# Strassen sums of the masked h: from a stored second copy in phase 1 to VectorE in phase 2, and 15 idle products on TensorE in the lead-in

## The chip, the cores and the metric

The program runs on the eight cores of one Trainium2 chip. Each core computes 2048 of the 16384 rows of the output, with the whole weights, and no core waits for another. The time is the device time of the slowest core, in microseconds. TensorE is called PE, VectorE DVE, ScalarE ACT, GpSimd POOL and SyncE SP.

## What is computed

```python
x = x + _layernorm(_L0_attn_ref(_layernorm(x), weight, bias, decay_value))   # two decayed prefix sums per row
x = x + _layernorm(_L0_ffn_ref(_layernorm(x), w_gate, w_up, w_down))

def _L0_ffn_ref(x, w_gate, w_up, w_down):      # 2048 -> 8192 -> 2048
    h = silu(x @ w_gate) * (x @ w_up)
    h_sparse = _sparsify_2to4(h)               # of each 4 neighbours the 2 largest by size stay
    return h_sparse @ w_down
```

## The kernel before

**Lead-in, 16 tiles of 128 rows.** DVE and ACT compute the first half of the layer (y) and its normalised form v; PE transposes v into vT by products with the identity eye (transposes(i), 16 products of 128 columns a tile, of a block of 128 rows, in two halves that ACT copies to vT). The first four tiles come before any other work of PE; the rest lie in phase 1.

**Phase 1, gate and up.** 64 units (g, sp): g is one of four groups of 512 rows, sp one of 16 slices of 512 hidden columns. A unit has four slots r; a slot is 32 products of 512 columns on PE into two PSUM banks (gp, pp). ACT takes silu of gp into sg, DVE multiplies with pp into h, and after slot 3 DVE masks the whole unit (eight operations). SP stores h to hsd. Three pairs of banks are in use, so a slot on PE waits for silu and product of the slot three before it.

Also in phase 1, between the slots, 32 items k of w_down are prepared: SP loads wf[k], DVE and ACT form the seven sums and copies that Strassen's method needs (sum_w, cast_w), and ACT stores them to wdc. And in 16 items n (A_ITEMS) the sums of h: SP loads four quarters of stored h into aw (load_aw), DVE forms five sums (sum_a, lines 760 to 771), SP stores them to hcd (store_aw). There is one aw; load_aw(n) waits in SP's queue until the stores of item n-1 have landed. The last item comes behind the last unit.

**Phase 2, down.** Two blocks P of 1024 rows. Each is a matrix product with halves A(row half, hidden half) and B, done as seven products in the order M1, M7, M4, M5, M2, M3, M6. A product is four pieces; a piece n (0 to 55) is 64 products on PE, eight banks by eight chunks, from pa (4096 columns of sums of h, 1 MB) and pb (8192 columns of wdc, 2 MB). For five of the seven, pa comes from hcd; M4 and M3 need one quarter alone, from hsd. There are five buffers of each; SP issues load_pb(n) and load_pa(n) as soon as piece n-5 is done (piece_done).

At the end of a product each bank is drained: ACT copies M1, M7, M4 and M5 into the accumulators ch; DVE adds or subtracts M4, M5, M2, M3 and M6 (add), with bn_stats where a quarter is complete (stat). evacuated(P, p, i) holds bank i of the next product until that is done. final(i) normalises a tile of 128 rows on DVE, with rsqrt_z(i) and finish(i) on ACT, and adds yb, which POOL loads again from yd; POOL then stores the output. Its queue has two yb buffers, so each load waits for a final. In block 0, finals 0 to 3 stand on DVE ahead of the drains of M6, finals 4 to 7 behind them. ACT does finish(0) to finish(7) ahead of its copies for block 1.

Every engine works in the order in which the program is written. The functions that the change touches, and what calls them:

Of the kernel before, what the change touches and what calls it, by code (L numbers as in the profile page):

```python
# [214 lines left out]
def build_core():  # L215
# [17 lines left out]
    with st:  # L233
# [33 lines left out]
        def AA(name, cols, dt, off):  # L267
# [68 lines left out]
        d_wf = [sem(f"d_wf{i}") for i in range(2)]  # L336
# [3 lines left out]
        d_ws = [sem(f"d_ws{i}") for i in range(2)]  # L340
        d_aw = sem("d_aw")
        s_aw = sem("s_aw")
        d_as = sem("d_as")
# [728 lines left out]
```

## Time and profile before

| | us |
|---|---|
| median of three runs | 2725.4 (2722.88 to 2729.45) |
| the profiled execution, its own time | 2719.84 |
| its span on the slowest core (6) | 2718.3 |
| spans of the other cores | 2707.4 to 2715.3 |

The granted clock is 0.993 to 0.995 on all eight cores. The rows further down are all of core 6, and times in them are us from the start of its span. Phase 1 reaches from about 113 to 1915 us, phase 2 from there to 2707 us.
### The profile page before, as it was taken

How to read it: one execution, taken by the hardware profiler on the slowest of the kernel's cores; microseconds unless marked ns; L12 is line 12 of the kernel's file. 1: busy time of each engine (PE TensorE's matmuls, PEld its weight loads, DVE VectorE, ACT ScalarE, POOL GpSimd, SP SyncE). 2: the span in 40 equal slices, each digit the busy share in tenths (PEclk: the TensorE clock that was granted, in tenths of full speed). 3: DMA queues.
4: the chain of work that ended last, by engine and by line, in shares of the span. 5: the costliest groups of instructions: out<-in, count | busy, mean ns of one | idle time of the engine just before them, and what ended most of it. 6: DMA issues, size and time to landing. Idle time of an engine off the chain costs nothing.

```text
span 2718.3 us, 30881 instructions; the slowest of 8 cores (2707.4 to 2718.3 us)
## 1 busy us (share of the span) xinstructions
PE 2556.0 (94%) x11793; PEld 1169.8 (43%) x12032; DVE 1289.3 (47%) x1394; ACT 633.8 (23%) x860; POOL 136.2 (5%) x261
## 2 busy tenths in 40 slices
PE   0499999999999999899999999999989999999998
PEld 0244444444444444344444444444434444444443
DVE  7999889354555444545465454554200124200135
ACT  5787776211111111111111111111000001200003
POOL 1011000000000000000000000000000000000001
PEclk9999999999999999999999999999999999999999
DMA  9899767669999999999997887966798668985566
GB/s 196 166 187 201 180 140 135 149 150 231 219 233 222 223 214 227 220 228 214 237 227 163 221 203 209 230 174 183 239 303 292 229 226 283 330 296 230 232 232 217
DMA packets 128496, 590.84 MB, mean 217 GB/s; under 512 B 10208, under 2 KB 10208, under 8 KB 110944
## 3 DMA queue, kind: packets, MB, share of 16 engines
q1 hardware_dynamic: 62160, 386.98, 43.0%
q0 software_dynamic: 37008, 143.15, 32.2%
q10 hardware_dynamic: 29184, 58.72, 9.4%
q8 instruction: 98, 1.61, 0.3%
q14 instruction: 46, 0.38, 0.1%
HBM read 531.67 MB, written 167.77 MB: 257 GB/s over the span
## 4 chain that ended last, share of the span: by engine, by line
PE 78%; DMA 15%; DVE 4%; issue 2%; ACT 1%; SPq 0%; POOL 0%; DVEq 0%; ACTq 0%; POOLq 0%
PE ps L635 28%; PE ps L632 26%; PE ps L662 24%; DMA aw<-hsd 7%; DMA hcd<-ax 5%; DMA yb<-yd 1%; DMA pa<-hcd 1%; DMA bb_s<-bb 1%; DMA out<-ch 1%; DVE S L717 0%; PE ps L610 0%; DMA xt<-x 0%; DVE S L724 0%; DVE S L728 0%; DVE xt L741 0%
## 5 line engine op out<-in xcount | busy, mean ns | idle before, releaser
L635 PE MATMUL ps<-vT,wpk 128*128 128x512 bf16 x4096 | 1555.8, 380 | 9.7 <-ACT vT L966 0.8
L632 PE MATMUL ps<-vT,wpk 128*128 128x512 bf16 x3929 | 1493.3, 380 | 16.8 <-DVE h L786 16.8
L662 PE MATMUL ps<-pb,pa 128*128 128x512 bf16 x3512 | 773.3, 380 | 18.6 <-DMA pa<-hcd 11.7
L632 PEld LDWEIGHTS ps<-vT,wpk 128*128 128x128 bf16 x4096 | 400.8, 98 | 503.3 <-issue 22.6
L635 PEld LDWEIGHTS ps<-vT,wpk 128*128 128x128 bf16 x4096 | 401.1, 98 | 483.2 <-issue 3.4
L662 PEld LDWEIGHTS ps<-pb,pa 128*128 128x128 bf16 x3584 | 351.0, 98 | 440.7 <-issue 19.7
L786 DVE TENSOR_TENSOR h<-sg,ps 128x512 bf16<-128x512 f32 x256 | 175.1, 685 | 650.5 <-ACT sg L997 646.3
L997 ACT ACTIVATE sg<-ps 128x512 f32<-128x512 f32 x256 | 152.4, 596 | 1237.1 <-PE ps L635 1200.4
L818 DVE TENSOR_TENSOR ch<-ch,ps 128x512 f32<-128x512 f32 x64 | 43.8, 684 | 398.3 <-ACT ch L1026 225.6
L559 POOL DMA_DIRECT2D wpk<-gu x208 | 110.0, 534 | 1668.8 <-PE ps L635 1595.2
L1026 ACT COPY ch<-ps 128x512 f32<-128x512 f32 x64 | 36.8, 588 | 366.5 <-PE ps L662 366.5
L610 PE MATMUL ps<-eye_s,vst 128*128 128x128 bf16 x256 | 20.1, 242 | 105.7 <-ACT vst L952 105.7
L810 DVE TENSOR_TENSOR h<-h,habs 128x2048 bf16<-128x2048 bf16 x64 | 78.4, 1225 | 7.0 <-DVE habs L807 0.5
L807 DVE TENSOR_TENSOR habs<-habs,t 128x2048 bf16<-128x2048 bf16 x64 | 78.4, 1225 | 6.7
L846 DVE SCALAR_TENSOR_TENSOR ch<-ch,rz,yb 128x1024 f32<-128x1024 f32 x32 | 39.6, 1280 | 71.7 <-DMA yb<-yd 71.7
L711 DVE TENSOR_TENSOR_SCAN S<-dvc,S 128x2048 f32<-128x2048 f32 x16 | 70.8, 4424 | 1.3
L717 DVE TENSOR_TENSOR_SCAN S<-dvc,u 128x2048 f32<-128x2048 f32 x16 | 70.7, 4418 | 0.2
L764 DVE TENSOR_TENSOR aw<-aw 128x2048 bf16<-128x2048 bf16 x16 | 19.5, 1221 | 100.1 <-DMA aw<-hsd 100.1
L610 PEld LDWEIGHTS ps<-eye_s,vst 128*128 128x128 bf16 x256 | 18.2, 109 | 109.2 <-issue 106.4
L820 DVE TENSOR_TENSOR ch<-ch,ps 128x512 f32<-128x512 f32 x32 | 21.9, 684 | 88.5 <-ACT ch L1026 88.5
L1013 ACT ACTIVATE ch<-ch,nbz 128x1024 f32<-128x1024 f32 x32 | 36.7, 1148 | 98.9 <-DVE ch L846 98.1
L590 POOL DMA_DIRECT2D out<-ch x30 | 15.8, 532 | 757.2 <-ACT ch L1013 755.4
(68 smaller groups left out, 1163.9 us busy)
## 6 DMA issues: line engine op xcount, KB each, us to landing
pb<-wdc SPq DMA_DIRECT2D x56, 2048.0 KB, 10.6
wpk<-gu POOLq DMA_DIRECT2D x208, 512.0 KB, 18.3
wf<-wd SPq DMA_DIRECT2D x32, 2048.0 KB, 19.8
wdc<-wo ACTq DMA_DIRECT2D x32, 1792.0 KB, 35.5
pa<-hcd SPq DMA_DIRECT2D x40, 1024.0 KB, 12.6
hsd<-h SPq DMA_DIRECT2D x64, 512.0 KB, 13.5
aw<-hsd SPq DMA_DIRECT2D x32, 1024.0 KB, 21.0
hcd<-aw SPq DMA_DIRECT2D x16, 1536.0 KB, 25.0
```

Of the source, the lines that this page charges most:

```text
L559: p.dma_start(out=wpk[BUF[n]][:, q * HB:(q + 1) * HB], in_=gu_d[c, :, q * HB:(q + 1) * HB]).then_inc(d_wg[BUF[n]], 16)
L632: t.matmul(gp[q % 3], wp[:, 256 * k:256 * k + 128], mv, start=(k == 0), stop=(k == KT - 1), skip_group_check=True)
L635: mm = t.matmul(pp[q % 3], wp[:, 256 * k + 128:256 * k + 256], mv, start=(k == 0), stop=(k == KT - 1), skip_group_check=True)
L662: mm = t.matmul(bank[i], pa[n % NPB][:, c * G + rt * 128:c * G + rt * 128 + 128], pb[n % NPB][:, c * HD + q * 512:c * HD + q * 512 + 512], ...
L711: v.tensor_tensor_scan(S0[:, :], dvc[:, 0:1].broadcast_to([128, D]), S0[:, :], 0.0, ALU.mult, ALU.add).then_inc(s_att, 1)
L717: v.tensor_tensor_scan(S1[:, :], dvc[:, 1:2].broadcast_to([128, D]), u_[:, :], 0.0, ALU.mult, ALU.add).then_inc(s_att, 1)
L786: v.tensor_tensor(hb[:, r * G:(r + 1) * G], sg[q % 2][:, :], pp[q % 3], ALU.mult).then_inc(s_h, 1)
L807: v.tensor_tensor(h3, h3, t1[:, :].unsqueeze(1).broadcast_to([128, 4, G]), ALU.is_ge).then_inc(s_msk, 1)
L810: v.tensor_tensor(hb[:, :], hb[:, :], habs[:, :], ALU.mult).then_inc(s_hs, 1)
L818: v.tensor_tensor(c, c, bank[i], ALU.add).then_inc(s_za, 1)
L846: v.scalar_tensor_tensor(zc, zc, rz[:, i:i + 1], yb[yi][:, c * HD:(c + 1) * HD], ALU.mult, ALU.add).then_inc(s_o, 1)
L997: s.activation(sg[q % 2][:, :], gp[q % 3], AF.Silu).then_inc(s_silu, 1)
```

## The change

1. sum_a, load_aw, store_aw, A_ITEMS and the tensor hcd are gone. hsd is laid out so that each half of a quarter is one row of 8 KB.
2. In phase 2 a piece whose product needs a sum (20 of 28 in a block) is loaded as two parts of h, 1 MB each: the first into pa, the second into pc (two buffers). DVE adds or subtracts pc in place on pa (sum_h), and PE waits for that (s_pc) in place of the load. The 16 pieces of M4 and M3 are loaded as before.
3. DVE's sums stand AHEAD = 3 pieces before their use: steps(P, p, 0, 4) puts sum_h of pieces s+3 to s+6 in front of the drains of the product whose pieces are s to s+3. For M6 of block 0 and M1 of block 1 a final stands behind each sum: finals 4 to 7 move from behind M6's drains to between the sums of M1.
4. There are four pb buffers (from five), five pa, two pc. SP's order for piece n is load_pb(n), load_pa(n + 1), load_pc(n).
5. wf and wo have three buffers each, from two, and the last items of w_down come up to one unit earlier.
6. Before the transposes of tile 3, PE waits for y of that tile and makes 12 products of 512 columns into a PSUM bank that nothing reads (warm), and three more behind them.

```diff
-NPB = 5
-COMB = {M5: 0, M7: 1, M6: 2, M1: 3, M2: 4}
+AHEAD = 3
+NPB, NPA, NPS = 4, 5, 2
+PARTS = {M1: ((0, 0), (1, 1)), M7: ((0, 1), (1, 1)), M4: ((1, 1), None),
+         M5: ((0, 0), (0, 1)), M2: ((1, 0), (1, 1)), M3: ((0, 0), None),
+         M6: ((1, 0), (0, 0))}
+SUMMED = [n for n in range(NP * NPC) if PARTS[n % NPC // NS][1]]
+SUM_N = {n: c for c, n in enumerate(SUMMED)}
...
+            def load_pc(n):
+                c = SUM_N[n]
+                b = c % NPS
+                if c >= NPS:
+                    y.wait_ge(s_pc, c - NPS + 1)
+                else:
+                    y.wait_ge(s_gu, LAST[[NL - 5, NL - 3][c]] + 1)
+                y.dma_start(out=pc[b][:, :], in_=part(n, 1)).then_inc(d_pc[b], 16)
...
             for n in range(NPB, NP * NPC):
                 load_pb(n)
-                load_pa(n)
+                if n + 1 < NP * NPC:
+                    load_pa(n + 1)
+                if n in SUM_N:
+                    load_pc(n)
...
+            def warm(n):
+                for _ in range(n):
+                    t.matmul(gp[0], eye[:, :], w1b[:, 0:512], start=True, stop=True,
+                             skip_group_check=True)
...
+                        if i == 3:
+                            t.wait_ge(d_cg, 32)
+                            t.wait_ge(s_y, 2 * i + 1)
+                            warm(12)
                         transposes(i)
+                        if i == 3:
+                            warm(3)
...
-                        t.wait_ge(d_pa[n % NPB], 16 * (n // NPB + 1))
+                        if n in SUM_N:
+                            t.wait_ge(s_pc, SUM_N[n] + 1)
+                        else:
+                            t.wait_ge(d_pa[n % NPA], 16 * (n // NPA + 1))
...
+            def sum_h(n):
+                if n not in SUM_N:
+                    return
+                c = SUM_N[n]
+                a, b = pa[n % NPA][:, :], pc[c % NPS][:, :]
+                v.wait_ge(d_pa[n % NPA], 16 * (n // NPA + 1))
+                v.wait_ge(d_pc[c % NPS], 16 * (c // NPS + 1))
+                if n % NPC // NS in (M7, M6):
+                    v.tensor_tensor(a, a, b, ALU.subtract).then_inc(s_pc, 1)
+                else:
+                    v.tensor_tensor(a, a, b, ALU.add).then_inc(s_pc, 1)
...
-            sum_a(NA - 1)
+            for n in range(AHEAD):
+                sum_h(n)
...
+            def steps(P, p, k0, k1, tiles=()):
+                for sc in range(k0, k1):
+                    sum_h(P * NPC + p * NS + sc + AHEAD)
+                    if sc < len(tiles):
+                        final(tiles[sc])
...
             for P in range(NP):
                 z0 = 8 * PRODS * P
+                steps(P, M1, 0, 4, range(8 * P - 4, 8 * P) if P else ())
+                steps(P, M7, 0, 4)
+                steps(P, M4, 0, 4)
                 for i in range(8):
                     v.wait_ge(s_zc, zc_n(P, M4, i))
                     add(P, i, 0, 0, ALU.add)
+                steps(P, M5, 0, 4)
...
+                steps(P, M3, 0, 4)
...
-                for rt in range(4):
-                    final(8 * P + rt)
+                steps(P, M6, 0, 4, range(8 * P, 8 * P + 4))
```

**VectorE from the last unit to the drains of M4, block 0.** Before, with the end of the last unit's sum_a (aw, ax) and then the first drains (ch are the accumulators, ps the banks):

```order
L767 TENSOR_TENSOR aw_79<-aw_79 128x2048 [waits s_aw]
L769 TENSOR_TENSOR aw_79<-aw_79 128x2048 [waits s_aw]
L771 TENSOR_TENSOR aw_79<-aw_79 128x2048 [waits s_aw]
L818 TENSOR_TENSOR ch4_99<-ch4_99,ps0 128x512 [waits s_zc]
L818 TENSOR_TENSOR ch4_99<-ch4_99,ps1 128x512 [waits s_zc]
L818 TENSOR_TENSOR ch5_100<-ch5_100,ps4 128x512 [waits s_zc]
L818 TENSOR_TENSOR ch5_100<-ch5_100,ps5 128x512 [waits s_zc]
```

Now, the last sums of M7 (subtractions, L755), those of pieces 12, 13 and 14 (M5), and then the same drains:

```order
L755 TENSOR_TENSOR pa0_81<-pa0_81,pc1_87 128x4096 [waits d_pa0,d_pc1]
L755 TENSOR_TENSOR pa1_82<-pa1_82,pc0_86 128x4096 [waits d_pa1,d_pc0]
L755 TENSOR_TENSOR pa2_83<-pa2_83,pc1_87 128x4096 [waits d_pa2,d_pc1]
L757 TENSOR_TENSOR pa2_83<-pa2_83,pc0_86 128x4096 [waits d_pa2,d_pc0]
L757 TENSOR_TENSOR pa3_84<-pa3_84,pc1_87 128x4096 [waits d_pa3,d_pc1]
L757 TENSOR_TENSOR pa4_85<-pa4_85,pc0_86 128x4096 [waits d_pa4,d_pc0]
L803 TENSOR_TENSOR ch4_100<-ch4_100,ps0 128x512 [waits s_zc]
L803 TENSOR_TENSOR ch4_100<-ch4_100,ps1 128x512 [waits s_zc]
L803 TENSOR_TENSOR ch5_101<-ch5_101,ps4 128x512 [waits s_zc]
```

The sums of the three pieces ahead stand between the last drained product and M4's drains, each with its waits for two loads; before, DVE had nothing there to wait for but the banks.

**VectorE ahead of the drains of M6, block 0.** Before, the last two of finals 0 to 3, then the drains:

```order
L834 BN_AGGR mvz<-st6z 128x2 [waits s_zs]
L841 SCALAR_TENSOR_TENSOR nbz<-mvz,rz,ncs 128x1 [waits s_rz]
L846 SCALAR_TENSOR_TENSOR ch6_101<-ch6_101,rz,yb0_91 128x1024 [waits d_yb0]
L846 SCALAR_TENSOR_TENSOR ch14_109<-ch14_109,rz,yb0_91 128x1024
L834 BN_AGGR mvz<-st6z 128x2 [waits s_zs]
L841 SCALAR_TENSOR_TENSOR nbz<-mvz,rz,ncs 128x1 [waits s_rz]
L846 SCALAR_TENSOR_TENSOR ch7_102<-ch7_102,rz,yb1_92 128x1024 [waits d_yb1]
L846 SCALAR_TENSOR_TENSOR ch15_110<-ch15_110,rz,yb1_92 128x1024
L818 TENSOR_TENSOR ch0_95<-ch0_95,ps0 128x512 [waits s_z,s_za]
```

Now, final 1, the sum of piece 29, final 2, the sum of piece 30, final 3:

```order
L831 SCALAR_TENSOR_TENSOR ch5_101<-ch5_101,rz,yb1_93 128x1024 [waits d_yb1]
L831 SCALAR_TENSOR_TENSOR ch13_109<-ch13_109,rz,yb1_93 128x1024
L757 TENSOR_TENSOR pa4_85<-pa4_85,pc1_87 128x4096 [waits d_pa4,d_pc1]
L819 BN_AGGR mvz<-st6z 128x2 [waits s_zs]
L826 SCALAR_TENSOR_TENSOR nbz<-mvz,rz,ncs 128x1 [waits s_rz]
L831 SCALAR_TENSOR_TENSOR ch6_102<-ch6_102,rz,yb0_92 128x1024 [waits d_yb0]
L831 SCALAR_TENSOR_TENSOR ch14_110<-ch14_110,rz,yb0_92 128x1024
L757 TENSOR_TENSOR pa0_81<-pa0_81,pc0_86 128x4096 [waits d_pa0,d_pc0]
L819 BN_AGGR mvz<-st6z 128x2 [waits s_zs]
L826 SCALAR_TENSOR_TENSOR nbz<-mvz,rz,ncs 128x1 [waits s_rz]
L831 SCALAR_TENSOR_TENSOR ch7_103<-ch7_103,rz,yb1_93 128x1024 [waits d_yb1]
L831 SCALAR_TENSOR_TENSOR ch15_111<-ch15_111,rz,yb1_93 128x1024
```

The drains of M6 follow behind the last row, so final 3 is behind sum 30. Between the drains of M6 and those of block 1's M4 the same pattern stands with sums 31 to 34 and finals 4 to 7.

**SyncE's queue in a run of summed pieces.** Before, two loads a piece (hcd is the tensor of stored sums):

```order
L466 DMA pb3_89<-wdc 128x8192 [waits s_z]
L487 DMA pa3_84<-hcd 128x2x2048 [waits s_z,d_as]
L466 DMA pb4_90<-wdc 128x8192 [waits s_b]
L487 DMA pa4_85<-hcd 128x2x2048 [waits s_b,d_as]
L466 DMA pb0_86<-wdc 128x8192 [waits s_b]
L487 DMA pa0_81<-hcd 128x2x2048 [waits s_b,d_as]
```

Now, three:

```order
L431 DMA pb0_88<-wdc 128x8192 [waits s_b]
L450 DMA pa2_83<-hsd 128x4096 [waits s_b]
L459 DMA pc0_86<-hsd 128x4096 [waits s_pc]
L431 DMA pb1_89<-wdc 128x8192 [waits s_b]
L450 DMA pa3_84<-hsd 128x4096 [waits s_b]
L459 DMA pc1_87<-hsd 128x4096 [waits s_pc]
```

The pc load is the last of each three, and it waits for a sum (s_pc) as well; the pb load ahead of it waits for the end of the piece four before it (s_b, or s_z for the last piece of a product).

## Rows read from the trace of the kernel before

**Rows 1.** Page: span, busy time by engine; a costly group (busy, mean ns | idle).
```profile
span 2718.3 us, 30881 instructions; the slowest of 8 cores (2707.4 to 2718.3 us)
PE 2556.0 (94%) x11793; PEld 1169.8 (43%) x12032; DVE 1289.3 (47%) x1394; ACT 633.8 (23%) x860; POOL 136.2 (5%) x261
...
L1013 ACT ACTIVATE ch<-ch,nbz 128x1024 f32<-128x1024 f32 x32 | 36.7, 1148 | 98.9 <-DVE ch L846 98.1
```

**Rows 2.** Waits of PE after 112 us: waited for, us in total, times, longest.
```profile
PE ps L632 <- DVE h L786: 16.8, 3, 10.3
PE ps L662 <- DMA pa<-hcd: 11.7, 1, 11.7
PE ps L662 <- ACT ch L1026: 3.2, 2, 3.0
```

**Rows 3.** Stretches behind four waits of PE: length, busy (count), granted clock, DMA share, GB/s.
```profile
1137.00:1143.00 6.00, 5.78 (x16) 0.58 1.01 247
1312.00:1317.00 5.00, 5.00 (x14) 0.59 1.00 290
1996.00:2002.00 6.00, 6.00 (x22) 0.77 0.98 285
2374.00:2379.00 5.00, 4.78 (x16) 0.66 0.97 300
```

**Rows 4.** Timeline of DVE in phase 1: start, length, line, operation, [idle before <- releaser].
```profile
1129.64 1.22 DVE L764 TENSOR_TENSOR aw<-aw 128x2048 bf16<-128x2048 bf16 x1 [22.39 <-DMA aw<-hsd]
```

**Rows 5.** End of phase 1 on DVE (timeline), then line L662 on PE.
```profile
1915.88 0.69 DVE L786 TENSOR_TENSOR h<-sg,ps 128x512 bf16<-128x512 f32 x1 [6.22 <-ACT sg L997]
...
1921.59 1.23 DVE L810 TENSOR_TENSOR h<-h,habs 128x2048 bf16<-128x2048 bf16 x1
...
L662 PE MATMUL ps<-pb,pa x3512: 377/379/635, 1914.9 to 2706.3; 128*128 128x512 bf16 x196
```

**Rows 6.** Issues of SP's queue around 2370 us (timeline).
```profile
2356.64 0.32 SPq L466 DMA_DIRECT2D pb<-wdc  x1
2357.11 0.37 SPq L487 DMA_DIRECT2D pa<-hcd  x1
2370.45 0.32 SPq L466 DMA_DIRECT2D pb<-wdc  x1
...
2389.08 0.32 SPq L466 DMA_DIRECT2D pb<-wdc  x1
```

**Rows 7.** DMA issues, 2100 to 2240 us: count, KB each, median us to landing.
```profile
pb<-wdc SPq DMA_DIRECT2D x10, 2048.0 KB, 10.4
pa<-hcd SPq DMA_DIRECT2D x6, 1024.0 KB, 12.5
```

**Rows 8.** DMA, 2290 to 2370 us: queues (packets, MB, share of 16 engines), an issue.
```profile
q1 hardware_dynamic: 2113, 15.91, 62.4%
q0 software_dynamic: 2098, 10.27, 36.9%
...
pa<-hcd SPq DMA_DIRECT2D x5, 1024.0 KB, 29.9
```

**Rows 9.** DMA issues, 2440 to 2640 us.
```profile
pa<-hcd SPq DMA_DIRECT2D x11, 1024.0 KB, 10.5
```

**Rows 10.** Timeline of DVE: a final, and the first drain after four of them.
```profile
2261.63 0.26 DVE L834 BATCH_NORM_AGGREGATE mvz<-st6z 128x2 f32<-128x24 f32 x1
...
2264.10 2.47 DVE L846 SCALAR_TENSOR_TENSOR ch<-ch,rz,yb 128x1024 f32<-128x1024 f32 x2
...
2303.21 0.69 DVE L818 TENSOR_TENSOR ch<-ch,ps 128x512 f32<-128x512 f32 x1 [0.35 <-PE ps L662]
```

**Rows 11.** Timeline of PE at the end of the lead-in.
```profile
111.28 1.87 PE L610 MATMUL ps<-eye_s,vst 128*128 128x128 bf16 x16 [13.97 <-ACT vst L952]
113.93 0.63 PE L635 MATMUL ps<-vT,wpk 128*128 128x512 bf16 x1 [0.78 <-ACT vT L966]
```

**Rows 12.** Timeline of DVE: the write of y of tile 3.
```profile
102.83 2.35 DVE L741 SCALAR_TENSOR_TENSOR xt<-S,ra,xt 128x2048 f32<-128x2048 f32 x1 [1.21 <-ACT ra L934]
```

More of the change, by code:

```diff
@@ L335, in build_core @@
         d_hs = [sem(f"d_hs{i}") for i in range(3)]
-        d_wf = [sem(f"d_wf{i}") for i in range(2)]
+        d_wf = [sem(f"d_wf{i}") for i in range(3)]
         s_wv = sem("s_wv")
@@ L339, in build_core @@
         s_wb = sem("s_wb")
[L340 to L343, printed above, removed]
+        d_ws = [sem(f"d_ws{i}") for i in range(3)]
         d_pb = [sem(f"d_pb{i}") for i in range(NPB)]
-        d_pa = [sem(f"d_pa{i}") for i in range(NPB)]
+        d_pa = [sem(f"d_pa{i}") for i in range(NPA)]
+        d_pc = [sem(f"d_pc{i}") for i in range(NPS)]
+        s_pc = sem("s_pc")
         d_yb = [sem(f"d_yb{i}") for i in range(4)]
@@ L418, in store_h @@
                 y.wait_ge(s_hs, u + 1)
-                y.dma_start(out=hs_d[g, sp, :, :],
+                o = 4 * G * (sp // 2 % 2)
+                y.dma_start(out=hs_d[g, sp % 2, sp // 4, :, o:o + 4 * G],
                             in_=h[u % 3][:, :]).then_inc(d_hs[u % 3], 16)
@@ L457, in load_pb @@
                     piece_done(y, n - NPB)
-                elif n < 4:
+                else:
                     y.wait_ge(s_gu, 4 * (UAT[n, NSP - 1] + 1))
-                else:
-                    y.wait_ge(s_gu, NSLOT)
                 if n < NS:
-                    for i in range(2):
-                        y.wait_ge(d_ws[i], 16 * 4 * (sc + 1))
+                    for k in range(max(8 * (sc + 1) - 3, 0), 8 * (sc + 1)):
+                        y.wait_ge(d_ws[k % 3], 16 * (k // 3 + 1))
@@ L466, in load_pb, with part @@
                 y.dma_start(out=pb[b][:, :],
                             in_=wdc_d[WSLOT[p], sc, :, :]).then_inc(d_pb[b], 16)
+            def part(n, j):
+                P, p, sc = n // NPC, n % NPC // NS, n % NS
+                a, half = PARTS[p][j]
+                if P == 0 and p == M1:
+                    hs_stored(y, d_hs, UAT[1, 4 * sc + 3])
+                return hs_d[2 * P + a, half, sc, :, :]
             def load_pa(n):
-                P, p, sc = n // NPC, n % NPC // NS, n % NS
@@ L576, in load_y @@
                 if b >= 2:
[L577 removed]
+                    piece_done(p, NP * NPC - NPB)
                 elif i >= 2:
@@ L780, in _ @@
                         sum_w(W_AT[u])
-                    if r == 2 and u in A_AT:
-                        sum_a(A_AT[u])
                     v.wait_ge(s_silu, q + 1)
@@ L859, in _ @@
                     stat(P, 0, 0, i, za_n(P, M5, i))
+                steps(P, M2, 0, 4)
                 for i in range(8):
@@ L879, in _ @@
                         final(8 * P + 4 + i // 2)
-                if P < NP - 1:
-                    for rt in range(4):
-                        final(8 * P + 4 + rt)
         @block.scalar
@@ L1014, in finish @@
                                  bias=nbz[:, i:i + 1]).then_inc(s_oa, 1)
-            for i in range(2):
-                s.wait_ge(d_ws[i], 16 * NWI // 2)
+            for k in range(NWI - 3, NWI):
+                s.wait_ge(d_ws[k % 3], 16 * (k // 3 + 1))
             for P in range(NP):
```

125 lines of the change are left out of this document (35 added, 90 removed).

## The prediction

> **What bounds the kernel now.** I read the page first: TensorE (PE) is busy 2556.0 of 2718.3 us [rows 1], so only what lies between its products can be won, and every new gap on it is paid in full. Next its waits, from the first gate product on: 16.8 us for DVE's h in three places (phase 1), 11.7 us for a pa load at the start of the second phase, 3.2 us for ScalarE's copy out of PSUM [rows 2]. A wait costs more than itself, since TensorE comes back at its lower clock. One minus the granted clock, times the stretch, gives what is lost: 0.42 x 6 = 2.5 us behind the wait of 10.3 us, 0.41 x 5 = 2.1 behind the second of the three, 0.23 x 6 = 1.4 behind the 11.7, 0.34 x 5 = 1.7 behind the 3.2 [rows 3]. What DVE waited for in phase 1 is aw: 22.39 us in one place, ahead of sum_a [rows 4]. Elsewhere phase 2 runs at one pace, 13.81 us a piece (2356.64 to 2370.45), except for one piece of 18.63 us, so that gap costs 4.8 with its clock [rows 6].
>
> I count pieces n = 0 to 55 (two blocks P of seven products of four pieces) and write T(n) for the end of piece n on TensorE. load_pb(n) of before is issued at T(n-5), so the issue at 2370.45 is T(31), and that gap lies in piece 32, the first of M7 in block 1.
>
> **Phase 1: what goes.** All of sum_a, its 32 loads and 48 stores go, and with them the only thing that made DVE late. The three waits go: -16.8, and their clock: -2.5 - 2.1 (behind the third, the shortest, the clock stayed up). That is -21.4 on core 6. The load of wf has three buffers in place of two and waits for the same store as before, so I cost it at nothing: its cover is some four units of 27.6 us. Nothing else in [rows 2] stands ready to take the place, so the gain is real; but the cores end at 2707.4 to 2718.3 us [rows 1], and one that waited less there gains less.
>
> **The 15 products.** Twelve wait for y of tile 3, which is written by 102.83 + 2.35 = 105.2 [rows 12], 6.1 us ahead of the transposes at 111.28 [rows 11]. A product takes 13.81/64 = 0.216 us at the full clock and 0.43 at half of it, so twelve take 5.2 at most and fit. Three more fall into TensorE's 0.78 us wait for the copy of vT [rows 11]. Won: the slow clock of the first gate products (0.63 us long, against 0.38 later) and half of eight transposes, at most 1.0 us; lost, if the clock doesn't rise, at most 0.5. I take -0.5.
>
> **Start of phase 2.** Before, piece 0 needed nothing from DVE. Now it waits for sum_h(0), which stands behind the mask of the last unit. TensorE's first product of phase 2 starts at 1914.9, DVE's last mask operation ends at 1921.59 + 1.23 = 1922.8 [rows 5]: 7.9 us. A sum of 128x4096 bf16 is twice one of 128x2048, 1.22 us [rows 4]: 2.4 us at most. With 0.1 for semaphores TensorE waits 10.4 us, and 1.4 to 2.5 for the clock; I take 1.4, as behind the 11.7. Against it stand the 11.7 + 1.4 of before, whose cause (loads queued behind the last aw chain) is gone. Net -1.3: one wait takes the place of the other.
>
> **The joints between products.** This term decides. DVE works strictly in written order, and steps() puts four sums ahead of each product's drains, the last of them three pieces ahead of its own use: for product pieces s to s+3 that is sum_h(s+6). Its third load, pc(s+6), is issued only at T(s+2), behind pb(s+6), whose buffer is piece s+2's. The drains behind it have to be done, bank 0 first, by T(s+3), since evacuated() holds the next product for them. So between T(s+2) and T(s+3), 13.81 us, there must fit: three loads (4.2 MB), a sum, an add.
> In before 3.1 MB are issued at this point. The pa load, issued 0.47 us behind pb [rows 6], lands 12.5 us later in block 0 [rows 7] and 10.5 in block 1 [rows 9]. One MB more costs from 2.6 us (what pa adds behind pb: 12.5 + 0.5 - 10.4) to 3.2 us (1.05 MB at the 26.2 MB in 80 us that went with all engines in use [rows 8]). So pc lands at T + 15.6 to 16.2 in block 0, 13.6 to 14.2 in block 1; I take 15.9 and 13.8. Then 2.4 for the sum, 0.69 for the add [rows 10] and 0.2 for semaphores: 19.2 and 17.1 us, against 13.81. TensorE waits 5.4 and 3.3 us, plus 2.1 and 1.7 for the clock: 7.5 and 5.0.
> Where: behind M4 (sum 14), M5 (18) and M3 (26), in both blocks, six joints. Behind M2 the fourth sum would be M3's, which has none; behind M1 and M7 nothing on DVE is waited for in block 0. Sum: 3 x 7.5 + 3 x 5.0 = +37.5.
> The Trainium skill ("DMA: Bandwidth & Descriptors", Specifications) puts what HBM gives one core at about 358 GB/s; 4.2 MB per 13.81 us are 304 GB/s, so by that figure no queue would build in a run of summed pieces. [Rows 7] agree as far as they go, with landings that stay at 12.5 us for 228 GB/s.
>
> **The join of the blocks.** Two places are worse, since final() stands between the sums. A final takes 4.9 us (2261.63 to 2264.10 + 2.47) [rows 10]. M6 of block 0: sum 27, final 0, sum 28, final 1, sum 29, final 2, sum 30, final 3, then the drains. Before, the four finals started at T(23) and the drains at 2303.21, just when the bank was ready [rows 10]. Now final 3 follows sum 30, whose pc is issued at T(26). Alone it lands at +15.9. But outputs and y loads share the engines here: in such a stretch SP's queue moved 15.91 MB in 80 us, 199 GB/s, beside 10.27 MB of GpSimd's, and pa landed after 29.9 us [rows 8]. The worst for pc is then 29.9 + 0.5 + 1.05 MB at 199 GB/s (5.3) = 35.7. I take 26, the middle, as the outputs now start a piece later and with less backlog. 26 + 2.4 + 4.9 + 0.9 = 34.2, less 13.8: a wait of 20.4 us, clock 2.5: +22.9 (from 12.8 to 32.6).
> Piece 32: M7 needs ScalarE's copies of M1, which in ScalarE's order stand behind finish(7), thus behind final 7, thus behind sum 34, whose pc is issued at T(30). 26 + 2.4 + 4.9 + 1.15 (ScalarE's finish [rows 1]) + 0.6 (its copy, put at DVE's add) + 0.2 = 35.2, less 13.8 is 21.4, clock 2.5; the 4.8 of before go off: +19.1 (from 9.0 to 28.8).
> The finals 8 to 11 start one piece later; four of them at 4.9 and the y loads still end about with TensorE: +1.5 (0 to 4).
>
> **Sum.** -21.4 - 0.5 - 1.3 + 37.5 + 22.9 + 19.1 + 1.5 = +57.8 us. The profiled execution took 2719.8 us, so 2777.6 on its base; the median of the runs is 5.6 us above it (2725.4), and I put the difference on that: 2783.2, 2783.
>
> **Rivals.**
> Contention stays small. The finals are spaced by sums now, so GpSimd's queue is half empty and pc lands near 15.9 at the join too. Then 12.8 + 9.0 in place of 42.0: 2763; with every joint as in block 1 (5.0) 2755. For it: cores differ, and block 1 has 10.5 us. Against it: 304 GB/s of loads plus 2.1 MB a tile is more than the 327 GB/s of [rows 8].
> Contention is worse. Four MB a piece at 199 GB/s take 21 us, so from piece 27 to 35 the backlog grows by 7 us a piece, and it spreads to the joints: 32.6 + 28.8, joints one us longer and a tail of 4: about 2812.
> The loads come in time, and it ends on the other side. The point is 13.8 - 2.4 - 0.9 = 10.5 us from a piece's end to the landing of pc. Below it the joints cost nothing, and the join is left with a final: 10.5 + 2.4 + 4.9 + 0.9 - 13.8 = 4.9 and 2 of clock; for piece 32 6 + 2 - 4.8. Sum -21.4 - 0.5 - 1.3 + 6.9 + 3.2 = -13.1: 2712. Against it: 10.5 is what three MB took where it was fastest [rows 9].
> Loads a little slower than that, pc at T + 11.6: joints of 1.1 us, at which I put no clock, as behind the shortest wait of phase 1 (6.6 in all), 8.0 and 4.3 at the join: -4.3, 2721, no change. By the fit in the Trainium skill ("DMA: Bandwidth & Descriptors", Anatomy of one DMA) a transfer takes 2.0 us plus its bytes at 436 GB/s, for 4.2 MB 11.6 us. The rows speak against it: 3.1 MB would take 9.2 us by it and took 13.0.
> That the change doesn't do what it says I see no room for: the order of DVE's instructions is as told.
>
> **How the numbers follow.** Forecast (2768 to 2800) 0.62; small contention (2753 to 2767) 0.16; worse contention (2800 and up) 0.13; in time 0.04; a little slower 0.05, of which a fifth ends a little below the bound. The two middle cases need 2753 to 2812 with their bounds, and I leave the last tenth out: 2752 to 2812. A difference of 0.2% (5.5 us) is about what a measurement here tells from none. Slower 0.91, same 0.04, faster 0.05.
>
> **What would show it.** In the profile after: no wait of the gate products for DVE's h in phase 1, and phase 2 starting some 21 us earlier; one wait of about 10 us at its first product; six waits of the down products for DVE's drains, 3 to 6 us, each with DVE waiting for pc just before; two of about 20 us at the join of the blocks, one for DVE, one for ScalarE's copy. It is wrong if pc lands within 11 us of a piece's end, or if phase 1 finds another wait in place of aw.

## The result, and the profile after

| | kernel before | changed kernel |
|---|---|---|
| median of the runs | 2725.4 us | 2793.1 us |
| ratio of the means, with its 95% interval | | 1.0241 (1.022 to 1.0263) |
| profiled execution, its own time | 2719.8 us | 2787.6 us |
| slowest core of it, span | core 6, 2718.3 us | core 1, 2786.1 us |
| core 6 of it, span | 2718.3 us | 2777.8 us |
| core 1 of it, span | 2712.1 us | 2786.1 us |

The changed kernel is slower by 2.4%. The prediction was 2783 (2752 to 2812) and slower at 0.91. In some executions the cores of one die show a lower granted clock and the time is some per cent longer; those are left out of all times and ratios here. Ratios below are to the kernel before, run on the same chip in the same series; its median was 2728 us there in the first series and 2721 in the two later ones, so ratios are compared across series, not times.

TensorE's waits on core 1, from the lead-in to the end, by releaser (sum, count, longest):

```profile
PE ps L645 <- DVE ch L803: 38.7, 5, 22.5
PE ps L645 <- ACT ch L1020: 22.2, 1, 22.2
PE ps L645 <- DVE pa L757: 10.2, 1, 10.2
PE ps L645 <- DVE ch L805: 8.1, 2, 4.7
```

This answers to [rows 2]. No wait for DVE's h is left in phase 1 (L615, L618), and none for a load in phase 2. In their place stand nine waits of the down products (L645). The timeline of TensorE on core 1 puts them in order (start, busy time, instructions; in brackets the idle time before):

```profile
1906.51 168.19 PE L645 MATMUL ps<-pb,pa 128*128 128x512 bf16 x768 [10.24 <-DVE pa L757]
2079.28 58.33 PE L645 MATMUL ps<-pb,pa 128*128 128x512 bf16 x256 [4.59 <-DVE ch L803]
2142.29 112.80 PE L645 MATMUL ps<-pb,pa 128*128 128x512 bf16 x512 [4.68 <-DVE ch L805]
2259.19 57.10 PE L645 MATMUL ps<-pb,pa 128*128 128x512 bf16 x256 [4.10 <-DVE ch L803]
2338.75 58.29 PE L645 MATMUL ps<-pb,pa 128*128 128x512 bf16 x256 [22.47 <-DVE ch L803]
2419.28 112.55 PE L645 MATMUL ps<-pb,pa 128*128 128x512 bf16 x512 [22.23 <-ACT ch L1020]
2535.92 57.01 PE L645 MATMUL ps<-pb,pa 128*128 128x512 bf16 x256 [4.09 <-DVE ch L803]
2596.36 112.35 PE L645 MATMUL ps<-pb,pa 128*128 128x512 bf16 x512 [3.44 <-DVE ch L805]
2712.14 57.10 PE L645 MATMUL ps<-pb,pa 128*128 128x512 bf16 x256 [3.43 <-DVE ch L803]
```

What the clock took behind each wait is in the windows view of core 1, ten microseconds from the restart on (window, its length, PE busy and count, granted clock, DMA share, GB/s); one minus the clock, times ten, is the loss:

```profile
1906.50:1916.50 10.00, 9.99 (x36) 0.77 0.97 270
2079.30:2089.30 10.00, 10.00 (x33) 0.70 0.89 329
2142.30:2152.30 10.00, 10.00 (x37) 0.78 0.88 323
2259.20:2269.20 10.00, 10.00 (x39) 0.83 0.91 342
2338.80:2348.80 10.00, 10.00 (x34) 0.71 0.97 323
2419.30:2429.30 10.00, 10.00 (x38) 0.81 0.97 347
2535.90:2545.90 10.00, 9.98 (x39) 0.84 0.78 326
2596.40:2606.40 10.00, 10.00 (x39) 0.83 0.84 356
2712.20:2722.20 10.00, 10.00 (x39) 0.83 0.57 241
```

Start 10.2 + 2.3 = 12.5 us; six joints 24.3 + 11.9 = 36.2; the two places at the join of the blocks 22.5 + 2.9 and 22.2 + 1.9 = 49.5. Together 98.2 us on core 1.

One more loss lies far ahead of these, and no wait stands before it. In phase 1, from about 131 to 147 us, the granted clock of cores 0 to 3 was 0.81, while TensorE was busy throughout; cores 4 to 7 had 1.00. Core 1, then core 6:

```profile
132.00:146.00 14.00, 14.00 (x55) 0.81 1.01 190
132.00:146.00 14.00, 13.95 (x66) 1.00 1.05 192
```

On core 1 the clock is 0.94 over the 50 us from 120 to 170, so 3.0 us are lost. No other profiled execution has it at this place, and what caused it is open.

One joint, the first, on SP's queue and on VectorE of core 1:

```profile
2060.95 0.32 SPq L431 DMA_DIRECT2D pb<-wdc  x1
2061.36 0.38 SPq L450 DMA_DIRECT2D pa<-hsd  x1
2061.84 0.38 SPq L459 DMA_DIRECT2D pc<-hsd  x1
```

```profile
2076.24 2.29 DVE L757 TENSOR_TENSOR pa<-pa,pc 128x4096 bf16<-128x4096 bf16 x1 [11.22 <-DMA pc<-hsd]
2078.45 4.86 DVE L803 TENSOR_TENSOR ch<-ch,ps 128x512 f32<-128x512 f32 x8
```

pc is issued 0.9 us behind pb and lands 14.4 us later, the sum takes 2.29, the first drain 0.68, and TensorE is back at 2079.28, 18.3 us behind pb's issue where a piece takes 13.8. In the page the two lines of the sums are new; neither is costly, but VectorE waits 541 us for pc ahead of them:

```profile
L757 DVE TENSOR_TENSOR pa<-pa,pc 128x4096 bf16<-128x4096 bf16 x24 | 54.9, 2290 | 347.1 <-DMA pc<-hsd 347.1
L755 DVE TENSOR_TENSOR pa<-pa,pc 128x4096 bf16<-128x4096 bf16 x16 | 36.7, 2291 | 193.6 <-DMA pc<-hsd 193.6
```

Ahead of piece 28 VectorE of core 1 does sum 30, final step 3, then the drains; its pc was issued at 2303.88 and landed after 28.3 us:

```profile
2332.15 2.29 DVE L757 TENSOR_TENSOR pa<-pa,pc 128x4096 bf16<-128x4096 bf16 x1 [12.15 <-DMA pc<-hsd]
2334.36 0.26 DVE L819 BATCH_NORM_AGGREGATE mvz<-st6z 128x2 f32<-128x24 f32 x1
2335.40 0.22 DVE L826 SCALAR_TENSOR_TENSOR nbz<-mvz,rz,ncs 128x1 f32<-128x1 f32 x1 [0.79 <-ACT rz L1000]
2335.54 2.47 DVE L831 SCALAR_TENSOR_TENSOR ch<-ch,rz,yb 128x1024 f32<-128x1024 f32 x2
2337.93 0.68 DVE L803 TENSOR_TENSOR ch<-ch,ps 128x512 f32<-128x512 f32 x1
```

Ahead of piece 32 it is sum 34, final step 7 and ScalarE's finish, with ScalarE's copy of M1 behind it; TensorE is back at 2419.28:

```profile
2411.56 2.29 DVE L755 TENSOR_TENSOR pa<-pa,pc 128x4096 bf16<-128x4096 bf16 x1 [12.66 <-DMA pc<-hsd]
...
2416.32 2.34 ACT L1007 ACTIVATE ch<-ch,nbz 128x1024 f32<-128x1024 f32 x2 [1.61 <-DVE ch L831]
2418.57 3.98 ACT L1020 COPY ch<-ps 128x512 f32<-128x512 f32 x8
```

The lead-in of core 1 on TensorE, which answers to [rows 11]:

```profile
105.99 4.16 PE L588 MATMUL ps<-w1b_s,eye_s 128*128 128x512 bf16 x12 [7.75 <-DVE ncs L730]
111.95 1.05 PE L581 MATMUL ps<-eye_s,vst 128*128 128x128 bf16 x16 [1.80 <-ACT vst L946]
112.84 0.81 PE L588 MATMUL ps<-w1b_s,eye_s 128*128 128x512 bf16 x3
113.81 0.38 PE L615 MATMUL ps<-vT,wpk 128*128 128x512 bf16 x1 [0.16 <-ACT vT L960]
```

The transposes take 1.05 us where they took 1.87, and the first gate product already runs at 0.38.

The tail, VectorE of core 1 (this answers to the last drains of block 1):

```profile
2742.51 2.48 DVE L831 SCALAR_TENSOR_TENSOR ch<-ch,rz,yb 128x1024 f32<-128x1024 f32 x2 [7.49 <-DMA yb<-yd]
...
2748.10 2.48 DVE L831 SCALAR_TENSOR_TENSOR ch<-ch,rz,yb 128x1024 f32<-128x1024 f32 x2 [1.07 <-DMA yb<-yd]
2750.50 0.68 DVE L803 TENSOR_TENSOR ch<-ch,ps 128x512 f32<-128x512 f32 x1
```

The last drains begin at 2750.50 with no wait for TensorE: final step 11 is late for y. The span ends 16.9 us behind TensorE's last product (2769.2); on core 6 of before it was 11.6.

### The profile page after: what moved, and what is told of

The parts are those of the page before. It is cut to its first block, busy times and chain, and to the rows that moved or that the text cites. A ratio compares the mean times of both kernels' runs of the same rounds, so it can differ in the third digit from the quotient of the medians.

```text
span 2786.1 us, 31038 instructions; the slowest of 8 cores (2774.2 to 2786.1 us)
## 1 busy us (share of the span) xinstructions
PE 2587.1 (93%) x12047; PEld 1174.6 (42%) x12047; DVE 1279.9 (46%) x1354; ACT 634.6 (23%) x860; POOL 136.2 (5%) x261
## 3 DMA queue, kind: packets, MB, share of 16 engines
q1 hardware_dynamic: 41040, 353.43, 36.2%
## 4 chain that ended last, share of the span: by engine, by line
PE 79%; DMA 7%; DVE 6%; issue 4%; ACT 3%; SPq 0%; DVEq 0%; ACTq 0%; POOL 0%; POOLq 0%
PE ps L615 28%; PE ps L618 28%; PE ps L645 22%; DMA pc<-hsd 5%; DMA xt<-x 1%; ACT junk L890 1%; DVE S L703 1%; DMA yb<-yd 1%; DVE S L714 1%; DVE S L710 1%; DVE S L697 1%; DVE xt L727 1%; DVE S L691 0%; DMA yd<-xt 0%; DVE ch L803 0%
## 5 line engine op out<-in xcount | busy, mean ns | idle before, releaser
L615 PE MATMUL ps<-vT,wpk 128*128 128x512 bf16 x4096 | 1554.0, 379 | 0.2 <-ACT vT L960 0.2
L618 PE MATMUL ps<-vT,wpk 128*128 128x512 bf16 x4096 | 1554.0, 379 | 0.0
L645 PE MATMUL ps<-pb,pa 128*128 128x512 bf16 x3584 | 793.7, 385 | 79.3 <-DVE ch L803 38.7
L615 PEld LDWEIGHTS ps<-vT,wpk 128*128 128x128 bf16 x4096 | 401.1, 98 | 483.3 <-issue 4.9
L618 PEld LDWEIGHTS ps<-vT,wpk 128*128 128x128 bf16 x4096 | 401.1, 98 | 482.8 <-issue 4.5
L645 PEld LDWEIGHTS ps<-pb,pa 128*128 128x128 bf16 x3584 | 354.5, 99 | 518.5 <-issue 108.4
L757 DVE TENSOR_TENSOR pa<-pa,pc 128x4096 bf16<-128x4096 bf16 x24 | 54.9, 2290 | 347.1 <-DMA pc<-hsd 347.1
L755 DVE TENSOR_TENSOR pa<-pa,pc 128x4096 bf16<-128x4096 bf16 x16 | 36.7, 2291 | 193.6 <-DMA pc<-hsd 193.6
L803 DVE TENSOR_TENSOR ch<-ch,ps 128x512 f32<-128x512 f32 x64 | 41.9, 673 | 64.4 <-PE ps L645 64.4
L774 DVE TENSOR_SCALAR habs<-h 128x2048 uint16<-128x2048 uint16 x64 | 44.4, 694 | 7.1 <-DVE h L770 0.5
## 6 DMA issues: line engine op xcount, KB each, us to landing
wdc<-wo ACTq DMA_DIRECT2D x32, 1792.0 KB, 23.1
pa<-hsd SPq DMA_DIRECT2D x56, 1024.0 KB, 11.7
hsd<-h SPq DMA_DIRECT2D x64, 512.0 KB, 10.2
xt<-x SPq DMA_DIRECT2D x16, 1024.0 KB, 12.5
```

The source lines that it names most:

```text
L615: t.matmul(gp[q % 3], wp[:, 256 * k:256 * k + 128], mv, start=(k == 0), stop=(k == KT - 1), skip_group_check=True)
L618: mm = t.matmul(pp[q % 3], wp[:, 256 * k + 128:256 * k + 256], mv, start=(k == 0), stop=(k == KT - 1), skip_group_check=True)
L645: mm = t.matmul(bank[i], pa[n % NPA][:, c * G + rt * 128:c * G + rt * 128 + 128], pb[n % NPB][:, c * HD + q * 512:c * HD + q * 512 + 512], ...
L757: v.tensor_tensor(a, a, b, ALU.add).then_inc(s_pc, 1)
L774: v.tensor_scalar(habs.bitcast(U16)[:, :], hb.bitcast(U16)[:, :], 0x7FFF, None, ALU.bitwise_and).then_inc(s_msk, 1)
```

## The experiments

The theory: everything lost in phase 2 comes from VectorE doing each sum three pieces ahead in written order, with a final step or drains behind it, while its pc is loaded last. The rival: phase 2 now reads 304 GB/s and is simply short of bandwidth, so the waits only move.

**1. Sums two ahead.** `AHEAD = 3` becomes `AHEAD = 2`; same loads, same sums.

```diff
-AHEAD = 3
+AHEAD = 2
```

> The changed kernel with AHEAD = 2 in place of 3: the last sum ahead of a product's drains is then sum_h(s+5), whose third load is issued one piece (13.8 us) earlier. Theory (drains held in DVE's order behind a sum whose pc is issued only at T(s+2)): the six joint waits of 3.4 to 4.7 us vanish, and with them their clock; the wait in front of piece 28 falls from 22.5 to about 5 us, the one in front of piece 32 from 22 to about 15; the wait of 10.2 us at the start of the phase stays. About 59 us less than the changed kernel: 2734 (2722 to 2750). Rival (the waits come from the traffic itself, 4.2 MB a piece and four pb buffers): the same loads in the same order, so no change, 2785 to 2795.

Measured: 2734.4 us, ratio 1.0024 (1.001 to 1.0039). TensorE on core 2:

```profile
1904.33 389.23 PE L645 MATMUL ps<-pb,pa 128*128 128x512 bf16 x1792 [10.24 <-DVE pa L757]
2303.39 57.86 PE L645 MATMUL ps<-pb,pa 128*128 128x512 bf16 x256 [9.83 <-DVE ch L803]
2385.42 334.07 PE L645 MATMUL ps<-pb,pa 128*128 128x512 bf16 x1536 [24.18 <-ACT ch L1020]
```

All six joints are gone, in both blocks, with no byte fewer to load: the rival falls for them. One number takes back 2.2 of the 2.4%. The join keeps 9.8 and 24.2 us, where about 5 and 15 were expected. So the time came out as expected though this part did not: other terms made up for it, among them the tail, which is 13.3 us on core 2 where core 1 of the changed kernel has 16.9. What holds piece 32 is taken up in experiments 5, 6 and 9.

**2. pc issued first.** Sums three ahead again; in SP's loop pc goes ahead of pb and pa.

```diff
             for n in range(NPB, NP * NPC):
+                if n in SUM_N:
+                    load_pc(n)
                 load_pb(n)
                 if n + 1 < NP * NPC:
                     load_pa(n + 1)
-                if n in SUM_N:
-                    load_pc(n)
```

> The changed kernel (AHEAD = 3) with SP's order for piece n turned to load_pc(n), load_pb(n), load_pa(n + 1): pc no longer stands behind pb, which waits for the end of the piece four before. Theory: pc(n) is issued one piece earlier, so the same waits go as with AHEAD = 2: 2734 (2722 to 2750). Rival (how far ahead DVE sums is what counts, not when the load is issued): joints stay at 3.4 to 4.7 us, 2785 to 2795.

Measured: 2732.4 us, ratio 1.0021 (1.001 to 1.0033); on core 1 waits of 10.2, 9.3 and 24.0 us and no other. The same cure from the other side: pc(n) now follows pb(n-1) and not pb(n), so it goes out one piece earlier. It still stands behind a wait for the end of a piece, but of the piece before.

**3. Final steps apart from the sums.** At the join, four final steps together ahead of four sums, as before the change.

```diff
-                steps(P, M1, 0, 4, range(8 * P - 4, 8 * P) if P else ())
+                if P:
+                    for rt in range(4):
+                        final(8 * P - 4 + rt)
+                steps(P, M1, 0, 4)
...
-                steps(P, M6, 0, 4, range(8 * P, 8 * P + 4))
+                for rt in range(4):
+                    final(8 * P + rt)
+                steps(P, M6, 0, 4)
```

> The changed kernel with its finals where they were before: 0 to 3 ahead of the sums of M6, 4 to 7 ahead of the sums of M1 in block 1. Theory: the six joints stay; at the join the sums now stand behind four finals paced by their y loads, so PE waits for sum 27 and sum 31 (about 11 us each) as well as for the drains in front of piece 28 (about 10), and nothing is won: 2795 (2783 to 2808). Rival (the finals between the sums alone make the two long waits): these fall to the 5 us of the kernel before, 2750 to 2760.

Measured: 2801.4 us, ratio 1.0277 (1.0252 to 1.0302). On core 5 TensorE waits at pieces 27 and 31 for the sum itself (17.3 and 16.9 us, L755 and L757), 12.1 at piece 28 and 10.7 at piece 54; the joints stay. The wait ahead of piece 32 is gone. The waits at 27 and 31 were expected at about 11, the one at piece 54 not at all. Moving the final steps out from between the sums wins nothing: grouped, they hold the sums up.

**4. A short sum.** The sum works on 256 of its 4096 columns; the other columns of pa stay unsummed. Loads and order are unchanged.

```diff
-                a, b = pa[n % NPA][:, :], pc[c % NPS][:, :]
+                a, b = pa[n % NPA][:, 0:256], pc[c % NPS][:, 0:256]
```

> The changed kernel with sum_h on 256 of the 4096 columns, so the rest of pa stays unsummed; all loads and waits are as they were. It tells what of a joint is the sum and what the loads. Theory: the sum is 2.1 us of each chain from T(s+2) to the first drain, so each joint wait falls by 2.1 us to 1.3 to 2.6, the start by 2.1, the long waits by 2 each plus what the backlog gives: about 25 us less, 2768 (2758 to 2776). Rival (DVE's own time hides beside PE's as its low busy share says): 2788 to 2795.

Measured: 2769.5 us, ratio 1.016 (1.0136 to 1.0184). The sum falls from 2.29 to 0.29 us. On core 1 the six joints fall from 24.3 to 13.3 us, single ones by 0.2 to 3.1; the mean of the eight cores falls from 24.3 to 14.3, 1.7 a joint, most of the sum's 2.0. So a joint is load plus sum plus drain in series, and the load is the larger part. At the join it is otherwise, and there the expectation missed: 21.5 and 25.3 remain on core 1, and the eight cores' means are 20.5 and 22.8 where they were 20.8 and 22.8. On core 1 pc now landed 29.5 and 32.2 us behind its issue, not 28.3 and 27.3: the loads took back what the sum gave.

**5. Both cures together.** Edits 1 and 2.

> The changed kernel with both edits of the first two runs together: VectorE sums two pieces ahead instead of three, and each second tile pc is issued ahead of the loads of pb and pa for the same turn. Each edit alone took away all six joint waits of about 5 us, and left the start (10.2 us) and two long waits: piece 28 (9.8 and 9.3 us) and piece 32 (24.2 and 24.0 us). Theory: these two are what is left of the same chain, a sum that waits for its pc with a final step and the drains queued behind it, so issuing pc earlier for a sum that is taken later shortens both: piece 28 under 2 us, piece 32 about 10 to 12 us, and a time of 2716 (2708 to 2724) where the kernel before has 2728. Rival: the two waits are set by the final steps and their loads of y alone; then they stay at 9 and 24 us and the time stays at 2734.

Measured: 2720.7 us, ratio 0.9984 (0.9953 to 1.0016). Half of it came: piece 28 waits 2.1 us on core 5, but piece 32 still 23.7. VectorE there:

```profile
2356.00 2.29 DVE L755 TENSOR_TENSOR pa<-pa,pc 128x4096 bf16<-128x4096 bf16 x1 [3.14 <-DMA pc<-hsd]
2358.21 0.26 DVE L819 BATCH_NORM_AGGREGATE mvz<-st6z 128x2 f32<-128x24 f32 x1
2359.25 0.22 DVE L826 SCALAR_TENSOR_TENSOR nbz<-mvz,rz,ncs 128x1 f32<-128x1 f32 x1 [0.79 <-ACT rz L1000]
2369.86 2.48 DVE L831 SCALAR_TENSOR_TENSOR ch<-ch,rz,yb 128x1024 f32<-128x1024 f32 x2 [10.40 <-DMA yb<-yd]
```

The wait for pc has shrunk to 3 us and one for y of 10 has come up behind it. At piece 32 my theory of the sums is incomplete.

**6. Final step ahead of the sum,** on top of 5.

```diff
                 for sc in range(k0, k1):
-                    sum_h(P * NPC + p * NS + sc + AHEAD)
                     if sc < len(tiles):
                         final(tiles[sc])
+                    sum_h(P * NPC + p * NS + sc + AHEAD)
```

> The kernel of the run before it (sums two ahead, pc issued first), and in the steps that hold a final step and a sum, VectorE does the final step first and then the sum, where it did the sum first. Theory: at the last such step ahead of piece 28 and of piece 32, the final step starts as soon as the one before has ended and its y has landed and no longer waits for a pc; ScalarE is through with the tile before piece 27 or 31 ends, so the wait at 28 is gone and that at 32 is under 5 us. Time 2710 (2702 to 2719). Rival: y lands as late as pc did (in the kernel before it was waited for 12 us at each final step), so the wait at 32 stays at 10 us or more, sums come later behind it, and the time is that of the run before it or above, 2716 to 2724.

Measured: 2720.2 us, ratio 0.9988 (0.9963 to 1.0013): nothing. Piece 32 waits 22.8 us on core 5; of the four final steps ahead of it the first waits 3.3 us for y, the others 13.1 to 14.6. The rival holds: y, on POOL's queue, is as late as pc was. y for tile 7 is issued at 2334.23 and used at 2369.07, 34.8 us.

**7. The first sum in phase 1,** on top of 6.

```diff
+                    if u == NU - 1 and r == 2:
+                        sum_h(0)
                     v.wait_ge(s_silu, q + 1)
...
-            for n in range(AHEAD):
+            for n in range(1, AHEAD):
                 sum_h(n)
...
+            load_pc(2)
             store_h(NU - 1)
             load_pb(3)
-            load_pc(2)
```

> The kernel of the run before it, with the sum for piece 0 done inside the last unit of phase 1, ahead of its third product on VectorE, where it stood behind the last mask, and with the load of the third pc ahead of the store of the last h on SP's queue. Theory: of the 10.2 us that TensorE waits at the start of phase 2, 7.8 are the last masks with the sum's 2.3 behind them; VectorE has 6.2 us idle between two products of the last unit, so the early sum costs phase 1 nothing, and what is left at the start is under 1 us. The gain is 9 to 11 us with the clock's loss behind the wait: 2700 (2693 to 2709). Rival: the wait moves to piece 1 or 2, whose sums still stand behind the mask and whose second tiles land some 13 us after their issue; it comes back there in full, and the time is within 2 us of the run before it.

Measured: 2707.6 us, ratio 0.993 (0.9894 to 0.9967), and 12.6 us under 6 in the same series: the start wait of 10.2 us is gone with its 2.3 of clock, and came back nowhere. On core 1 what is left are 2.2 us at piece 28 and 21.3 at piece 32.

**8. The 15 products alone,** in the kernel before.

> The kernel before with nothing but the 15 products without use around the last transposes of the lead-in; phase 2 is the old one. The prediction put them at -0.5 us. In the profile of the changed kernel the sixteen last transposes take 1.05 us where they took 1.87, and the first products behind them run at once at 0.38 us a pair of columns' group where the first eight or so ran at 0.58 to 0.63. Theory: 0.8 us at the transposes and 0.5 to 1 behind them, less what the three products between cost: -1.0 us, 2726.5 where before has 2727.5, and inside the interval of a measurement. Rival: the products steal what they give (they wait for the same operands), and the difference is 0 or +0.5.

Measured: ratio 0.9993 (0.9963 to 1.0023). On core 2, the slowest of the profiled execution, the tenth gate product begins 3.8 us behind the start of the transposes, where it was 6.1 in before. So 2.3 us are won from the transposes on. Against the start of the span the gain on this core is 1.4 (116.18 against 117.54), as its transposes began 0.9 later; such starts differ by as much between the cores of one execution. Neither can be seen in the time. On this core TensorE waits 17.8 us for DVE's h later in phase 1, where it was 14.8, so the gain may be taken back in before's wait for aw; but on core 6 that wait is 10.1 against 16.8, and the cores differ by more than the gain. Where the gain goes stays open.

**9. y issued first,** on top of 7: the fastest version.

```diff
                 t = i % 4
+                if i + 2 < NT - 2:
+                    load_y(i + 2)
                 p.wait_ge(s_oa, 2 * (i + 1))
...
-                if i + 2 < NT - 2:
-                    load_y(i + 2)
```

> The fastest kernel so far (sums two ahead, pc first, final step ahead of the sum, first sum in phase 1), with one edit on POOL's queue: y for row tile i+2 is loaded as soon as VectorE is through with y of tile i, ahead of the two stores of output i, where it was issued behind them. In the run without it VectorE waits 12 to 15 us for y at each of the final steps 3, 5, 6 and 7, the load is issued some 4.6 us after VectorE's last use of the buffer and lands 15 to 18 us after its issue, and TensorE waits 20 to 22 us at piece 32 for a copy that is queued on ScalarE behind the last finish. Theory: the spacing of the final steps is set by y, so with y issued 4.6 us earlier, and its bytes ahead of the 1 MB of output, each wait falls by 5 to 9 us, the last finish ends 10 to 20 us earlier, and the wait at piece 32 falls to 5 us (0 to 12): 2694 (2688 to 2702) against 2708 for the kernel without it. Rival: the queue gets a share of the bandwidth only, the output stores then run at the same time as pb, and the wait stays at 15 us or more: 2703 to 2709.

Measured: 2694.0 us, ratio 0.99 (0.9881 to 0.992), 1% under the kernel before. TensorE on core 6, from 1860 us to the end, has two waits:

```profile
2347.35 44.34 PE L645 MATMUL ps<-pb,pa 128*128 128x512 bf16 x192 [11.38 <-ACT ch L1022]
2391.97 290.24 PE L645 MATMUL ps<-pb,pa 128*128 128x512 bf16 x1344 [0.28 <-DMA pb<-wdc]
```

The time is the expected one (2694), the way to it is not quite. Piece 32 came down to 11.4, not 5, and VectorE still waits 13 to 14 us for y at the last three steps:

```profile
2304.41 2.48 DVE L833 SCALAR_TENSOR_TENSOR ch<-ch,rz,yb 128x1024 f32<-128x1024 f32 x2 [14.16 <-DMA yb<-yd]
...
2323.22 2.48 DVE L833 SCALAR_TENSOR_TENSOR ch<-ch,rz,yb 128x1024 f32<-128x1024 f32 x2 [12.95 <-DMA yb<-yd]
...
2343.01 2.48 DVE L833 SCALAR_TENSOR_TENSOR ch<-ch,rz,yb 128x1024 f32<-128x1024 f32 x2 [13.94 <-DMA yb<-yd]
```

They follow each other at 19 to 20 us, in which POOL's queue moves 2.1 MB (y and output): 106 GB/s, beside SP's loads. Both queues moved as many packets here: from 2265 to 2345 us SP's 1804 with 17.67 MB, POOL's 1806 with 8.68 MB. SP's packets were twice as large, and so was its share; before the change it was the same, 2113 and 2098 packets [rows 8]. The chain of final steps began earlier, it doesn't run faster; y for tile 7 was issued at 2307.44 and used at 2343.01.

**10. y first in the changed kernel.** The same edit, alone.

> The changed kernel with that one edit on POOL's queue alone. In it VectorE waits for pc and not for y in front of the two long waits (pieces 28 and 32, 22.5 and 22.2 us). Theory: in the changed kernel the sums set the pace of the final steps, so earlier y takes nothing from either wait: 2793 where the changed kernel has 2793 (2789 to 2796), and the two waits stay within 2 us. Rival: y is the limit there too, and each wait falls by 5 us or more: 2775 to 2785.

Measured: ratio 1.023 (1.021 to 1.025), which can't be told from 1.0241. The two long waits are 22.4 and 23.1 us on core 6, where it had 20.7 and 22.8: earlier y takes nothing from them, so there the sums' pc was the limit. But the span now ends 11.6 us behind TensorE's last product, and not 17.3 on that core, so the tail was y.

**11. The first sum in phase 1 in the changed kernel.** The edit of 7, alone.

> The changed kernel with one edit: the sum for piece 0 stands inside the last unit of phase 1 and the load of the third pc ahead of the store of the last h. Theory: the start wait of 10.2 us (and the low clock behind it) goes and nothing else does, since the six joints and the two long waits come from sums taken three ahead later on: 2781 (2778 to 2785) where the changed kernel has 2793. Rival: phase 2 is paced by its loads, and an earlier start only makes the next waits longer: 2789 to 2793.

Measured: ratio 1.0199 (1.0175 to 1.0224). The difference to 1.0241 times 2722 is 11.4 us, against 12 expected, at the edge of what the two intervals tell. On core 5 the start wait is gone and the other eight stand (3.2 to 6.1, 22.2 and 23.2 us).

## Why the prediction was right, and where it was off

By its steps, the predicted figure beside that of the trace:

| step | predicted | core 6 | core 1 |
|---|---|---|---|
| phase 1 and the 15 products | -21.9 | -23.0 | -16.6 |
| start, joints, join | +78.2 | +76.8 | +85.4 |
| tail | +1.5 | +5.7 | +5.2 |
| sum | +57.8 | +59.5 | +74.0 |

- **Phase 1.** The three waits for h and their clock went, and no wait took their place. Core 1 won 6.4 us less than core 6. Of that 3.2 are that it had less of these waits before (13.6 us against 16.8), and 3.0 are the stretch at a clock of 0.81. Right for the core it was worked out on.
- **The 15 products** were put at -0.5. Experiment 8 can't tell that from nothing. Where their gain can be read it was put too small: 2.3 us from the transposes on, as some nine gate products had run at half the clock and not a few.
- **Start of phase 2.** 10.4 us predicted, 10.24 measured; the clock 2.3, not 1.4, as I took the row behind a wait for a load and not the upper bound of 2.5. Experiments 7 and 11 show it as a cause. The 11.7 us that went against it are booked here, but stood some 69 us on, ahead of piece 5; the sum is the same.
- **Joints.** Six, at the places named. Predicted 37.5, measured 24.3 + 11.9 = 36.2 on core 1. The first block's waits came out at 4.1 to 4.7 and not 5.4 (pc at T + 15.4 instead of 15.9), block 1 at 3.4 to 4.1 against 3.3. Experiments 1, 2 and 4 show each of the three parts in the chain: the place of the sum, the place of pc in the queue, the sum's length.
- **Join.** Waits of 20.4 and 21.4 predicted, 22.5 and 22.2 measured, since pc lands 29.7 us behind T(26) and 28.3 behind T(30) instead of 26; the final step, 3.7 us and not 4.9, took part of that back. The range had it, but the 26 was a choice, the middle between an undisturbed landing and the worst, and no row showed it: that it came within 4 us is in part luck. The row of pa's 29.9 us was nearer. That ScalarE's copy behind the last finish is the releaser of piece 32 was right, that sums are its only cause was half the story: with the sums cured, y held it (experiments 5, 6 and 9).
- **Tail.** Mis-sized: +1.5 was put on four final steps that "end about with TensorE"; it was 5 to 6, because y for step 11 lands late, as experiment 10 shows.
- **What the 10 us between 2783 and 2793 are.** On core 6, from whose rows the sum was made, the steps add to 57.8 and the trace has 59.5. But the time is that of the slowest core, and core 6 was the slowest before because it had waited most. Of the eight cores it grew least; the mean grew by 68.3 us. Core 1 was 6.2 us faster than core 6 before: it had waited less in phase 1 and for loads and copies in phase 2 (10.3 + 0.3 us against 11.7 + 3.2). It lost 74.0, of which 3.0 are the stretch at 0.81. Between the slowest cores lie 67.8 us. The prediction named this ("one that waited less there gains less") and didn't price it. That step failed. These are two single executions: in others the slowest core is another. But in all four of the changed kernel one core of each pair (0 and 1, 2 and 3, and so on) ends 3.9 to 9.6 us behind the other, and which of the two it is changes. Why is open.
- **Rivals.** Small contention (2753 to 2767) is out: pc lands at 28 us at the join. Worse contention is out too: the wait doesn't spread to the joints. The fit of the Trainium skill ("DMA: Bandwidth & Descriptors", Anatomy of one DMA) is given there for single transfers on GpSimd's path; the estimate from it for the three loads together, pc at 11.6 us, is out for SyncE's queue: pc took 14.4 us from its own issue at the first joint. The 358 GB/s that the prediction compares with were passed on short stretches: 406 to 411 GB/s over 5 to 6 us behind the joints of block 1 on core 1.

## What to carry to other kernels

When work on an in-order engine is done ahead of its use, how far ahead is a cost as well as a cover: the instruction that waits for a late load holds everything written behind it, and here one step less ahead was worth 2.2% with the same bytes and the same arithmetic. Ask of each prefetched operation what stands behind it in its engine's order and which load of its group is issued last. And take the gain of a removed wait from every core, not from the slowest alone: that one had most to win, and the time goes to one that had less.

## What was not expected of the hardware

- A run of 256 down products takes 55.41 us at the full clock. Behind the joints of core 1 it took 57.0 to 58.3. In experiment 4 waits of 1.58 and 1.83 us (core 1) and of 1.05, 2.52 and 2.90 us (core 0) were followed by 55.41, one of 2.01 us (core 1) by 57.10. So behind short waits the loss is nothing or some 1.7 us, and long ones cost little more: 3.0 behind 4.6 us, 2.9 behind 22.5.
- A 1 MB load of y on POOL's queue, 21 us in the median of experiment 6, took 35 us from issue to use at the join, while SP's loads ran beside it.
- Where SP's and POOL's queues both had work, they moved as many packets each (1804 and 1806, experiment 9), so the queue with the smaller packets got the smaller share of the bytes. Whether larger packets on POOL's queue would bring y earlier is not tested.
- The granted clock can fall on one die without a wait: 0.81 on cores 0 to 3 from about 131 to 147 us of the changed kernel's profiled execution, 1.00 on cores 4 to 7.
- In phase 2 the DMA engines of the changed kernel's core 1 moved 323 to 356 GB/s in most of the windows above, with all eight cores at work, and TensorE on this core never waited for a load.
